# A four-layer transformer stack on one core: choosing ties with one comparison, and adding the last quarter's x in PSUM

**Profile.** How to read it: one execution, slowest core, us unless ns; L and a number is a source line. 1 busy time by engine, 2 the same in 40 slices (tenths; PEclk the granted TensorE clock), 3 DMA queues, 4 the chain that set the end, 5 groups by cost and what they waited for, 6 DMA issues and landing times.

```text
span 421.1 us, 7892 instructions
## 1 busy us (share of the span) xinstructions
PE 365.3 (87%) x2667; PEld 279.8 (66%) x2684; DVE 300.2 (71%) x874; ACT 200.8 (48%) x441; POOL 200.2 (48%) x305
## 2 busy tenths in 40 slices
PE   5967899999998978664798879999999998999981
PEld 3445566666665545442587568888788886888871
DVE  4239799889878745888997777684588775667443
ACT  3102676667576763863356244545443345434331
POOL 9720243534334461775233154564556563647561
PEclk9989999999999999989799899999999999999998
DMA  3545653652543200000000030120122022121301
GB/s 109 170 128 153 183 153 118 180 156 83 152 150 104 99 7 0 2 1 0 3 0 0 2 122 31 50 76 16 39 85 91 27 66 87 26 76 63 114 0 51
DMA packets 30311, 31.27 MB, mean 74 GB/s; under 512 B 3616, under 2 KB 23456, under 8 KB 30272
## 3 DMA queue, kind: packets, MB, share of 16 engines
q1 hardware_dynamic: 28539, 29.80, 22.9%
q10 hardware_dynamic: 1733, 0.99, 0.9%
HBM read 21.99 MB, written 8.59 MB: 73 GB/s over the span
## 4 chain that ended last, share of the span: by engine, by line
PE 45%; DVE 9%; issue 2%; POOL 2%; ACT 1%; ACTq 0%; POOLq 0%; DVEq 0%
PE mm L1741 27%; PE dn L1741 12%; DVE above L1450 3%; PE tr L1741 1%; DVE bst L1504 1%; POOL act_lo L1298 1%; PE tr L1767 1%; DVE x L1524 1%; PE tr L1776 1%; DVE thr L1461 1%; PE mm L1705 1%; POOL rstd L1269 1%; ACT x L1199 1%; PE tr L1717 1%; DVE met L1458 1%
## 5 line engine op out<-in xcount | busy, mean ns | idle before, releaser
L625 DVE TENSOR_REDUCE mx<-abank 128x2 f32<-128x512 f32 (+1 forms) x96 | 63.8, 683 | 25.6 <-PE abank L784 25.4
L509 ACT ACTIVATE probs<-bbank 128x512 f32<-128x512 f32 x96 | 55.5, 599 | 29.7 <-PE bbank L800 28.7
L407 POOL TENSOR_SCALAR_AFFINE_SELECT probs<-probs 128x1024 f32<-128x1024 f32 x32 | 35.0, 1094 | 70.1 <-ACT probs L509 70.1
L1298 POOL TENSOR_TENSOR act_lo<-act_in,act_hi 128x256 fp32r<-128x256 f32 x72 | 53.1, 759 | 24.8 <-ACT act_hi L1416 24.1
L1741 PE MATMUL mm<-hT_hi,w_hi 128*128 128x512 f32 x144 | 58.4, 405 | 0.4 <-DVE uw L1664 0.4
L1741 PE MATMUL mm<-hT_hi,w_lo 128*128 128x512 f32 x144 | 57.2, 397 | 0.0
L1741 PE MATMUL mm<-hT_lo,w_hi 128*128 128x512 f32 x144 | 56.9, 395 | 0.0
L1304 POOL TENSOR_TENSOR act_in<-half,uw 128x256 f32<-128x256 f32 x32 | 31.0, 970 | 50.8 <-DVE uw L1664 50.8
L1648 DVE SCALAR_TENSOR_TENSOR half<-half,mm 128x512 f32<-128x512 f32 x36 | 24.6, 685 | 42.0 <-ACT half L1421 41.9
L1416 ACT CAST act_hi<-act_in 128x256 fp32r<-128x256 f32 x72 | 27.5, 405 | 37.9 <-DVE act_in L1667 32.5
L1741 PE MATMUL dn<-w_hi,act_hi 128*128 128x256 f32 x144 | 41.0, 285 | 4.8 <-POOL act_lo L1298 4.8
(11 more groups left out here) (252 smaller groups left out, 806.5 us busy)
## 6 DMA issues: line engine op xcount, KB each, us to landing
wb<-shares SPq DMA_DIRECT2D x32, 256.0 KB, 3.3
qT<-pieces SPq DMA_DIRECT2D x16, 224.0 KB
pieces<-piece SPq DMA_DIRECT2D x15, 192.0 KB, 4.7
kT<-pieces SPq DMA_DIRECT2D x14, 192.0 KB
x<-in_L_attn_x SPq DMA_DIRECT2D x8, 256.0 KB, 3.5
out<-x SPq DMA_DIRECT2D x8, 256.0 KB, 2.9
pieces<-piece SPq DMA_DIRECT2D x15, 128.0 KB, 3.8
w<-in_L_ffn_w_down SPq DMA_DIRECT2D x1, 1024.0 KB, 5.3
```

The source lines that it names most:

```text
L407: pool.affine_select(out=part, in_=part, compare_op=ALU.is_ge, fill=0.0, base=0, pattern=[[0, 8], [1, P]], channel_multiplier=-1).then_inc ...
L509: act.activation(probs[:, u, k % 6, :], bbank[n % 3][:, :], ACT.Exp, scale=SCALE).then_inc(b_exp, 1)
L625: dve.tensor_reduce(mx[:, t, par, pairs[0]:pairs[-1] + 1], abank[n % 2][:, :].rearrange("p (h s) -> p h s", h=len(pairs)), AX.X, ALU.max). ...
L1298: pool.tensor_tensor(act_lo[:, j % 2, at].bitcast(F32R), act_in[:, j % 2, at], act_hi[:, j % 2, at], ALU.subtract).then_inc(lo_ok, 1)
```

**Starting point.**

- time, median of 3 runs: 421.56 us (421.38 to 423.07)
- the profiled execution, its own time: 423.7 us
- its span in the profile: 421.1 us
- granted TensorE clock, mean: 0.976
- busy: PE / DVE / ACT / POOL: 365.3 / 300.2 / 200.8 / 200.2 us
- share of the chain that ended last: PE / DVE / POOL / ACT: 45% / 9% / 2% / 1%

**Reference program.**

```python
x = _layernorm(x + _L0_attn_ref(x, ...))
x = _layernorm(x + _L0_ffn_ref(x, ...))
x = _layernorm(x + _L1_attn_ref(x, ...))
x = _layernorm(x + _L1_ffn_ref(x, ...))

# _L0_ffn_ref
S = jax.nn.softmax(xf @ router_w + router_b, axis=-1)
G, idx = jax.lax.top_k(S.T, k)            # k = 128 tokens for each expert; equal values: lowest index first
out = jnp.einsum('ekh,hd->ekd', xf[idx], expert_w) + expert_b
y = zeros.at[idx.reshape(-1)].add((G[..., None] * out).reshape(-1, h))

# _L1_ffn_ref
eo = jnp.einsum('tef,efd->ted', jax.nn.silu(g) * u, w_down)
moe = jnp.einsum('te,ted->td', w_dense, eo)
sh = jax.nn.silu(ht @ sw_gate) * (ht @ sw_up) @ sw_down
return moe + sh
```

**Change tried.** For the ties, ACT computes the sign of `cand - fine` (1 below the threshold, 0 at it, -1 above it). DVE adds 4096 times this sign to the tie numbers. TensorE accumulates the counts that the two limits need in two columns, so one operation makes both limits from PSUM; one comparison with the limit then chooses both the values above and the kept ties, and multiplies by the values. In the last quarter, DVE does all of the last expert's gating in halves, and the second half's low part as well; PE adds x into `dn` by four products with the identity matrix; statistics and normalisation read `dn` in PSUM, and each of the two stores waits only for the engine that normalises its own tiles.

```diff
         def sum_of(q, t):
+            return dn[t // 2][:, (t % 2) * C:(t % 2 + 1) * C] if q == Q - 1 else x[:, QT * q + t, :]
...
         def normalise(eng, i, q, tiles):
+                xin = sum_of(q, t) if i == 2 else x[:, n, :]
...
             def store(q):
-                normed(sp, 2, q)
+                if q < Q - 1:
+                    normed(sp, 2, q)
                 for h in range(2):
+                    if q == Q - 1:
+                        sp.wait_ge((ln_dve, ln_act)[h][2], 2 * Q)
...
-                    for h in range(2):
+                    for h in range(1 if j == LAST else 2):
...
-                if i < Q * EX and i % EX > 0:
+                if i < LAST and i % EX > 0:
...
+            act.wait_ge(fin_ok, 1)
+            act.activation(junk[:, :], fine[:, :], ACT.Sign, bias=cand[:, 0:1], scale=-1.0).then_inc(side_ok, 1)
...
+            dve.wait_ge(dve_c, v)
+            dve.wait_ge(side_ok, 1)
+            v = tick(dve.scalar_tensor_tensor(over[:, :, :].rearrange("p j t -> p (j t)"), junk[:, :], FAR,
+                                              nth[:, :, :].rearrange("p j t -> p (j t)"), ALU.mult, ALU.add))
             dve.wait_ge(totals, ROUNDS + 1)
-            v = tick(dve.tensor_copy(tot[:, :], tr[1][:, 8:13]))
-            dve.wait_ge(dve_c, v)
-            v = tick(dve.tensor_scalar(lim[:, 0:1], tot[:, 0:1], -1.0, float(TOP), ALU.mult, ALU.add))
-            dve.wait_ge(dve_c, v)
-            v = tick(dve.tensor_tensor(lim[:, 1:2], lim[:, 0:1], tot[:, 1:2], ALU.subtract))
-            dve.wait_ge(dve_c, v)
-            v = tick(dve.tensor_tensor(lim[:, :], lim[:, :], tot[:, 3:5], ALU.subtract))
+            v = tick(dve.tensor_scalar(lim[:, :], tr[1][:, 8:10], -1.0, float(TOP), ALU.mult, ALU.add))
             dve.wait_ge(dve_c, v)
             for j in range(2):
-                v = tick(dve.scalar_tensor_tensor(tie[:, j, :], nth[:, j, :], lim[:, j:j + 1], tie[:, j, :],
-                                                  ALU.is_le, ALU.mult))
-            dve.wait_ge(dve_c, v)
-            v = tick(dve.tensor_tensor(over[:, :, :], over[:, :, :], tie[:, :, :], ALU.add))
-            dve.wait_ge(dve_c, v)
-            dve.tensor_tensor(over[:, :, :], over[:, :, :], bits.rearrange("p (j t) -> p j t", j=2), ALU.mult).then_inc(chosen, 1)
+                w = dve.scalar_tensor_tensor(over[:, j, :], over[:, j, :], lim[:, j:j + 1], bits[:, j * P:(j + 1) * P],
+                                             ALU.is_le, ALU.mult)
+            w.then_inc(chosen, 1)
...
+                    if i == 2 and q == Q - 1:
+                        dve.wait_ge(dn_ps, 2 * EX * Q - 1 + (n - n0) // 2)
+                    v = tick(dve.bn_stats(bst[:, n, :], sum_of(q, n - n0) if i == 2 else x[:, n, :]))
...
+            def gated_last(i):
+                h, k = half[:, i % 2, :], i // EX * E1 + i % EX - 1
+                parts = (early, late)
+                for n, at in enumerate(parts):
+                    dve.wait_ge(sil_ok, i + 1)
+                    dve.scalar_tensor_tensor(h[:, at], h[:, at], 1.0, gb[:, at], ALU.add, ALU.mult).then_inc(mul_ok, 1)
+                dve.wait_ge(gu_ps, 2 * (i + 1))
...
+                for n, (at, done) in enumerate(zip(parts, (act_ok, act_b))):
+                    dve.tensor_tensor(uw[:, i % 2, at], ub[:, at], wb[:, k % WB, at], ALU.mult).then_inc(uw_ok, 1)
+                    dve.wait_ge(uw_ok, i + 1 + n)
+                    dve.wait_ge(mul_ok, i + 1 + n)
+                    dve.tensor_tensor(act_in[:, i % 2, at], h[:, at], uw[:, i % 2, at], ALU.mult).then_inc(done, 1)
+                dve.wait_ge(hi_ok, 2 * i + 2)
+                dve.wait_ge(dn_ps, 2 * (i - 1))
+                dve.tensor_tensor(act_lo[:, i % 2, late].bitcast(F32R), act_in[:, i % 2, late], act_hi[:, i % 2, late],
+                                  ALU.subtract).then_inc(lo_last, 1)
...
-            pe.matmul(tr[1][:, 8:11], same, cnt[:, :], start=True, stop=True)
-            pe.matmul(tr[1][:, 11:13], before, cnt[:, 1:3], start=True, stop=True).then_inc(totals, 1)
+            for j in range(2):
+                pe.matmul(tr[1][:, 8 + j:9 + j], same, cnt[:, 0:1], start=(j == 0), stop=False, skip_group_check=True)
+            pe.matmul(tr[1][:, 9:10], same, cnt[:, 1:2], start=False, stop=False, skip_group_check=True)
+            pe.matmul(tr[1][:, 8:10], before, cnt[:, 1:3], start=False, stop=True, skip_group_check=True
+                      ).then_inc(totals, 1)
...
+            def carry():
+                normed(pe, 1, Q - 1)
+                for t in range(QT):
+                    pe.matmul(dn[t // 2][:, (t % 2) * C:(t % 2 + 1) * C], ident[:, :], x[:, QT * (Q - 1) + t, :],
+                              start=False, stop=False, skip_group_check=True)
             def down(i):
                 q, e = divmod(i, EX)
+                if i == LAST:
+                    carry()
                 for t in range(QT):
                     if t % 2 == 0:
                         pe.wait_ge(hi_ok, 2 * i + t // 2 + 1)
-                        pe.wait_ge(lo_ok, 2 * i + t // 2 + 1)
+                        if i == LAST and t == 2:
+                            pe.wait_ge(lo_last, 1)
+                        else:
+                            pe.wait_ge(lo_ok, 2 * i + t // 2 + 1)
```

More of the change, by code:

```diff
@@ L1036, in rest_of_layers @@
         cnt = sb("cnt", [P, 3], BF16)
+        FAR = 4096.0
         gsum = sb("gsum", [P, NT])
@@ L1124, in rest_of_layers @@
         topped = sem("topped")
+        fin_ok, side_ok = sem("fin_ok"), sem("side_ok")
         lgT_ps, lgT_sb = sem("lgT_ps"), sem("lgT_sb")
@@ L1129, in rest_of_layers @@
         EX = E1 + 1
+        LAST = Q * EX - 1
+        lo_last = sem("lo_last")
         def thresholds(r):
@@ L1191, in follow, with sum_of @@
                 emit_expert(i, lambda: [emit_stage(g, q) for g, q in beside.get(i, ())])
+        def sum_of(q, t):
+            return dn[t // 2][:, (t % 2) * C:(t % 2 + 1) * C] if q == Q - 1 else x[:, QT * q + t, :]
         def normalise(eng, i, q, tiles):
             eng.wait_ge(ln_rs[i], 2 * (q + 1))
-            for n in tiles:
-                n += QT * q
+            for t in tiles:
+                n = QT * q + t
+                xin = sum_of(q, t) if i == 2 else x[:, n, :]
                 if eng is nc.scalar:
-                    w = nc.scalar.activation(x[:, n, :], x[:, n, :], ACT.Identity, bias=shift[:, 0, n:n + 1],
+                    w = nc.scalar.activation(x[:, n, :], xin, ACT.Identity, bias=shift[:, 0, n:n + 1],
                                              scale=rstd[:, 0, n:n + 1])
                 else:
-                    w = eng.tensor_scalar(x[:, n, :], x[:, n, :], rstd[:, 0, n:n + 1], shift[:, 0, n:n + 1], ALU.mult,
+                    w = eng.tensor_scalar(x[:, n, :], xin, rstd[:, 0, n:n + 1], shift[:, 0, n:n + 1], ALU.mult,
                                           ALU.add)
@@ L1462, in _ @@
             dve.wait_ge(cand_ok, ROUNDS)
-            v = tick(dve.tensor_scalar(cand[:, :], thr[:, ROUNDS % 2, 0:1], 0.5 * 2.0 ** -LOW, None, ALU.add))
-            dve.wait_ge(dve_c, v)
+            dve.tensor_scalar(cand[:, :], thr[:, ROUNDS % 2, 0:1], 0.5 * 2.0 ** -LOW, None, ALU.add).then_inc(fin_ok, 1)
+            dve.wait_ge(fin_ok, 1)
             dve.tensor_scalar(over[:, :, :].rearrange("p j t -> p (j t)"), fine[:, :], cand[:, :], None, ALU.is_gt,
@@ L1503, in statistics @@
                 for n in range(n0, n1):
-                    v = tick(dve.bn_stats(bst[:, n, :], x[:, n, :]))
+                    if i == 2 and q == Q - 1:
+                        dve.wait_ge(dn_ps, 2 * EX * Q - 1 + (n - n0) // 2)
+                    v = tick(dve.bn_stats(bst[:, n, :], sum_of(q, n - n0) if i == 2 else x[:, n, :]))
                 dve.wait_ge(dve_c, v)
@@ L1622, in stage @@
                     statistics(1, q)
-                elif g == DONE:
+                elif g == DONE and q < Q - 1:
                     add_down(q)
                 elif g == STAT2:
-                    dve.wait_ge(dn_add, 2 * (q + 1))
+                    if q < Q - 1:
+                        dve.wait_ge(dn_add, 2 * (q + 1))
                     statistics(2, q)
@@ L1668, in gated @@
                                       ).then_inc(act_ok, 1)
+            def gated_last(i):
[5 more added lines that the diff above has]
+                dve.wait_ge(gu_ps, 2 * (i + 1))
+                dve.wait_ge(wb_in[k % WB], 16 * (k // WB + 1))
+                dve.wait_ge(act_ok, i - 1)
+                dve.wait_ge(act_b, i - 1)
+                dve.wait_ge(lo_ok, 2 * (i - 1))
+                for n, (at, done) in enumerate(zip(parts, (act_ok, act_b))):
[7 more added lines that the diff above has]
+                                  ALU.subtract).then_inc(lo_last, 1)
             def add_down(q):
@@ L1679, in expert @@
             def expert(i, side):
-                if i < Q * EX:
+                if i < LAST:
                     gated(i)
+                elif i == LAST:
```

(1 more changed line is left out.)

**Outcome.** The edit saved 0.59% of the run time.

The changed kernel took 419.81 us (median of 10 runs, 418.53 to 422.69), the kernel before 421.97 us in the 10 runs that go with it. The ratio is 0.9941, 95% interval 0.9920 to 0.9963: 2.5 us less (1.6 to 3.4); the two medians alone differ by 2.2 us. Its profiled execution took 418.95 us, with a span of 416.4 us.

The account below looks back on a forecast made before the run. The prediction took serial chains, not engine throughput, to set the time in the choice of ties and the tail: 0.8 + 0.9 + 0.3 = 2.0 us off 421.56 gives 419.6 us, range 418.6 to 420.9.

Parts of the forecast that it names:

- second likeliest case: Whole kernel: faster by over 0.5%, below 419.45 us; chance 0.42.
- the likeliest: Whole kernel: time within 0.5% of the 421.56 us before; chance 0.54.
- The choice of ties: Between prefix counts and transposed result, DVE alone: 2.27 us becomes 1.35, saving 0.9 us, of which 0.8 reaches the end.
- The 0.15 us set down for gaps: In the new choice of ties on DVE: some 0.15 us of gaps within the 1.35 us.
- The 0.1 us taken off for a loss on the way: From ties to kernel end: most of the 0.9 us saving should arrive; 0.8 counted.
- The identity products push the last down products back by 0.35 us: Tail on PE: four fp32 products take 1.72 us in 1.30 us of idle time, delaying the last products about 0.35.
- The addition of 1.33 us vanishes, reading PSUM costs 0.1; net 0.9: Tail: adding x vanishes, statistics start on the first bank while PE fills the second; PSUM reads cost perhaps 0.1 us.
- The first store no longer waits for ACT and goes 0.35 us earlier, worth 0.3: Kernel end: first store issued about 0.35 us earlier; the stores' transfers overlap, so it counts 0.3 us.
- Finer gating of the last expert gains nothing: Last expert on DVE: both input halves are ready before the delayed last products, so finer gating gains nothing more.
- The slower case, clock at half for the identity products: Tail: identity products take twice 1.72 us, tail loses 0.7 us, early gain absorbed: 422.3 us; slower by over 0.5%: 0.04.

**Why the prediction was right, and where its terms were off.**

The forecast was 419.6 us, 2.0 us less, as the sum of 0.8 for the choice of ties, 0.9 for the addition of x in PSUM, and 0.3 for stores that no longer wait for both engines. The kernel took 419.81 us, 2.5 us less by the ratio (1.6 to 3.4). As a ratio that is 0.6% faster, the forecast's second likeliest case (0.42); the time itself lies in the likeliest, within 0.5% of the 421.56 us it started from (0.54). The main cause is two serial stretches made shorter: 1.03 us where DVE alone chooses among the ties, and 1.31 us after the last expert, where nothing else is left to run. With the choice of ties alone changed the kernel took 0.9956 of before (0.9933 to 0.9979), with the last quarter alone 0.9972 (0.9950 to 0.9993).

**The choice of ties, 0.9 us forecast, 0.8 counted.** From the first comparison with the final threshold to the transposes it went from 4.10 to 3.07 us. The prices read from the old rows held: wide operation 0.43 (0.42 forecast), limits 0.15, two comparisons 0.61 (0.62). The 0.15 us set down for gaps were not there: the whole took 1.14 us (195.29 to 196.43), not 1.35, and it began 0.11 us later after the tie numbers than the old steps did. The 0.1 us taken off for a loss on the way was unneeded: additions that delayed the transposes of the new choice by 1.12 us came out as 1.17 us at the last experts. On top of this the transposes were done before TensorE's clock fell to 1.2 GHz about 4.4 us after the comparison, where before they ran into the fall at 4.2 us: the operation that waits for them started 1.20 us earlier, not 1.03. That 0.17 us is luck in part: with x added by DVE the clock fell 2.3 us after the comparison, and the same operation started at 3.80 us instead of 3.55.

**The identity products push the last down products back by 0.35 us.** The mechanism was right, the size was off; by its own terms it would have been 0.42 (1.72 less 1.30 us of idle time). PE took them into the idle time before the last expert; the down products behind them began 0.09 us later than before, counted from the 35th expert's first down product (2.98 against 2.89), and DVE could begin its statistics 0.19 us later than the old addition. The price of 1.72 us for four products ran from the first pass to the last one's full length; the next product started 1.54 us after the first pass (405.83 to 407.37), and 1.45 us was what stood open from start to start: the identity products began 1.44 us after the 35th expert's first down product, and the last down products had begun at 2.89 us before.

**The addition of 1.33 us vanishes, reading PSUM costs 0.1; net 0.9.** The statistics began 1.18 us earlier and took 1.43 us from PSUM, 1.41 from SBUF. So this term was 1.15 us up to the start of normalising (7.66 us after the 35th expert's first down product instead of 8.81), not 0.9: the push and the price of PSUM were both set too high.

**The first store no longer waits for ACT and goes 0.35 us earlier, worth 0.3.** This step failed: it was worth 0.15. It took DVE's normalisation at its old price, 0.73 us for two tiles against ACT's 1.09. From PSUM DVE took 0.99 us and ACT 1.02, so the two engines finished together and both stores went out together, 0.15 us sooner than before after the start of normalising (1.02 against 1.17). With x added by DVE and the split wait kept, DVE read SBUF, took 0.74 us and the first store went out at 0.77 us; from the start of normalising to the end it was 4.04 us instead of 4.35 in the whole change and 4.51 before. The Trainium skill, "VectorE: DVE Perf Modes", section "Why PSUM operands drop a tier", says that an fp32 operation with one tensor source loses its double rate when an operand lies in PSUM. The traces agree in direction: one such tile took 538 ns from PSUM and 409 ns from SBUF, while the statistics took 416 and 411 ns.

**Finer gating of the last expert gains nothing.** Right: with it undone, last down products, statistics and end stood at 2.97, 4.14 and 12.01 us, as in the whole change. With x added by DVE, so without the identity products, it gained 0.29 us (last down products at 2.60 instead of 2.89 us); the identity products use that up.

**The slower case, clock at half for the identity products.** It did not occur: the passes ran at 0.22 us each (1.73 us for eight in the chain of waits), the same as in the row of before that the price was read from, 0.86 for four.

So the sum came out near in part by luck, since its errors cancelled: 0.2 too little for the ties, 0.25 too little for the addition, 0.15 too much for the stores, 2.34 us in all against 2.0. The range of 418.6 to 420.9 held the time.

Not all of the tail's 1.31 us reached the time. With the last quarter alone changed the mean span fell by 1.46 us but the mean time by 0.90, because the time outside the span was 2.4 to 2.9 us in ten of 12 runs and 1.7 to 2.0 in the 23 of before. The forecast had no term for it, and its cause is open.

One thing the forecast could not see: the profile of before had a stretch of 3.3 us at 1.2 GHz on the critical path, at the first expert. It cost about 0.7 us there (212.88 against 212.19 us from the comparison to the 35th expert's first down product, for the same kernel without it) and belongs to the execution. Whoever compares the two profiles alone reads 4.7 us; 1.5 of them lie in the unchanged attention, 0.7 are this stretch, and 0.2 are the transposes that finished before the clock fell.

**What to carry to other kernels.**

Where a chain of small operations on one engine stands between two busy stretches, count the operations and their spacing from the old rows: here a saving of 1.0 us there reached the last experts whole (1.1 to 1.2). Filling PE's idle time with an addition is cheap, but look at who reads the sum next: moving an operand from SBUF to PSUM made DVE's normalisation 0.25 us longer, which used up most of the 0.3 us that a split wait of the stores would have given. When several parts of a change shorten the same wait, price each one with the others in place. And time the kernel besides reading its span: part of a saving in the span can be missing from the time.

**What the runs showed of the hardware that was not expected.**

The granted clock's low stretches come and go between executions of one kernel. In eight profiles there was one at the first expert (41 to 45 us after the comparison) in two, one at 55 to 59 us in two, and none at either place in four; the same kernel before had one at the first expert in its first profile and none in its second. What PE had done before does not tell the two apart: in the 4 us up to that place it was busy for 2.21 us in each (232.9 to 236.9, and 233.9 to 237.9), and in the window in which the clock fell it was busy for 1.99 of 2.00 us. Another low stretch is in all eight profiles: it begins 1.6 to 4.4 us after the comparison, around the choice of ties, where PE waits for DVE (2.81 us before, 1.74 after), and ends 9 to 13 us after it. An unlucky place costs 0.7 us (at the first expert) to about 1.3 us (55 to 59 us, 212.37 against 211.07 us), as much as either half of this change. The unchanged kernel took 419.4 to 424.3 us over all its runs, so the differences here had to be read from fixed marks in the traces, and the sum from many timed runs.

ACT normalised a tile from PSUM in 560 ns and from SBUF in 591 ns, the other way round from DVE's 538 and 409 ns (medians of the whole change's profile).
